# Recommendation tower with three cross layers: w1's rests split anew between GpSimd and VectorE, and w1's loads put later

## What was changed

GpSimd does the rests of chunks 7, 8 and 9 instead of 4 to 9, each ahead of one of the first three gathers of group 3; before, all six stood ahead of that group's gathers. VectorE does chunks 0 to 6: 3 behind x1_low(0), 4 and 5 ahead of tile 0, 6 inside it. On SyncE's queue the load of w1's second piece is issued behind w0's sum instead of ahead of the constants, and pieces 2 to 4 behind the arrival of the embeddings of group 0. ScalarE's order at the start is altered to match (x_rep ahead of w_hi of chunks 2 and 3, w_hi of chunks 4 and 5 behind x1_high, x0t_out and block_out(1)). The layer-0 pair products of group 3 start one chunk later.

```diff
--- before.py
+++ after.py
@@ -79,7 +79,7 @@
 
 
 
-FIRST_LAYER_SLOTS = (None, None, (-2, 2, 3), (0, 2, 5), (4, 3, 5), (0, 3, 6), (0, 3, 6))
+FIRST_LAYER_SLOTS = (None, None, (-2, 2, 3), (1, 2, 5), (4, 3, 5), (0, 3, 6), (0, 3, 6))
 
 
 def width(c):
@@ -299,13 +299,12 @@
         def w1_cols(c):
             return slice(c * PER * MAPS, min((c + 1) * PER, FIELDS) * MAPS)
 
-        DVE_LOW = 4
+        DVE_LOW = 7
 
         @block.sync
         def _(sp):
             sp.dma_start(ids_sb[:, :, :], ids_f).then_inc(s_ids, 16)
             sp.dma_start(w0_raw[:, :, :], w0ab).then_inc(s_w0, 16)
-            load_w1(sp, 1)
             consts = [(mask_sb[:, :], mask), (field_sel[:, :], fields),
                       (b0_col[:, :], b0.rearrange("(p a) -> p a", a=1)),
                       (b2_col[:, :], b2.rearrange("(p a) -> p a", a=1)),
@@ -337,9 +336,9 @@
 
 
             sp.wait_ge(s_w0sum, 1)
-            load_w1(sp, 2)
+            load_w1(sp, 1)
             sp.wait_ge(s_emb[0], 16 * GATHER_C[0])
-            for c in range(3, CHUNKS // 2):
+            for c in range(2, CHUNKS // 2):
                 load_w1(sp, c)
             for g in range(MOVED, 5):
                 store(g)
@@ -412,9 +411,9 @@
             pool.wait_ge(s_idx, 1)
             for q in range(GATHER_0[3]):
                 gather(q)
-            for c in range(DVE_LOW, CHUNKS):
-                w1_low(c)
             for q in range(GATHER_0[3], GATHER_EARLY):
+                if q - GATHER_0[3] + DVE_LOW < CHUNKS:
+                    w1_low(q - GATHER_0[3] + DVE_LOW)
                 gather(q)
             for tile in range(LAST):
                 sum_parts(tile)
@@ -517,14 +516,15 @@
             w1_high(0)
             w1_high(1)
             block_out(0)
+            rep_out(0)
             w1_high(2)
-            rep_out(0)
-            for c in range(3, 6):
-                w1_high(c)
+            w1_high(3)
             act.wait_ge(s_const, 16 * 5)
             x1_high(0)
             x0t_out(0)
             block_out(1)
+            w1_high(4)
+            w1_high(5)
             act.activation(b2_16[:, :], b2_col[:, :], ACT.Copy, scale=float(DIM)).then_inc(s_b2, 1)
             for tile in range(TILES):
                 g = GROUP_OF[tile]
@@ -843,19 +843,23 @@
             dve.memset(x0_t[:, :, :, FIELDS:COLS], 1.0).then_inc(s_set, 1)
             dve.wait_ge(s_w0, 16)
             dve.tensor_tensor(w0_sum[:, :], w0_raw[:, 0, :], w0_raw[:, 1, :], ALU.add).then_inc(s_w0sum, 1)
+            blocks_out(0)
             w1_low(0)
-            blocks_out(0)
             w1_low(1)
             for q in range(len(STEPS[0])):
                 pair_product(0, q)
             w1_low(2)
-            w1_low(3)
             dve.wait_ge(s_const, 16 * 5)
             x1_low(0)
+            w1_low(3)
             blocks_out(1)
+            w1_low(4)
+            w1_low(5)
             for tile in range(TILES):
                 for c in range(CHUNKS):
                     at = CHUNKS * tile + c
+                    if tile == 0 and c == 1:
+                        w1_low(6)
                     for h, slots in SLOTS:
                         if at == slots.x1_low:
                             x1_low(h)
```

## The computation

```python
e = jnp.stack([tbl_0[ids[:, 0]], ..., tbl_38[ids[:, 38]]], axis=1)   # (1024, 39, 16) fp32
x0 = xk = e
for idx, s in enumerate([128, 128, 128]):
    w = weights[idx].reshape(39, fk, s)               # fk = 39, 128, 128
    out = jnp.einsum('bid,bjd,ijs->bsd', x0, xk, w) + biases[idx][None, :, None]
    outs.append(out)
    xk = out
z = jnp.sum(jnp.concatenate(outs[1:], axis=1), axis=-1)              # (1024, 256)
h = jnp.concatenate([z, dense_ctx], axis=1)
h = jnp.maximum(h @ W_top1 + b_top1, 0.0)             # 272 x 512
h = jnp.maximum(h @ W_top2 + b_top2, 0.0)             # 512 x 256
y = h @ W_top3
```

## Where the time went without the edit

| | before |
|---|---|
| time, median of 3 runs | 202.09 us (201.82 to 202.85) |
| profiled execution | 202.28 us, span 200.5 us on the slowest core (195.0 to 200.5) |
| TensorE busy | 176.0 us (88%) |
| VectorE busy | 138.5 us (69%) |
| ScalarE busy | 126.4 us (63%) |
| GpSimd busy | 136.0 us (68%) |
| chain that ended last | TensorE 71%, GpSimd 12%, DMA 4%, another core or an unknown queue 3% |

### One profiled run, no edit

How to read it: one execution, slowest core, us unless ns; L and a number is a source line. 1 busy time by engine, 2 the same in 40 slices (tenths; PEclk the granted TensorE clock), 3 DMA queues, 4 the chain that set the end, 5 groups by cost and what they waited for, 6 DMA issues and landing times.

```text
span 200.5 us, 2930 instructions; the slowest of 8 cores (195.0 to 200.5 us)
## 1 busy us (share of the span) xinstructions
PE 176.0 (88%) x808; PEld 141.2 (70%) x808; DVE 138.5 (69%) x404; ACT 126.4 (63%) x428; POOL 136.0 (68%) x141
## 2 busy tenths in 40 slices
PE   0028499997499999999999999999999999998995
PEld 0028398785387777877777777787777887877994
DVE  1055245979159969987899887699995988896002
ACT  2042259764355778977677976789776999972012
POOL 2787547878888685895679788987866756680000
PEclk9999679999658999999999999999999999999999
DMA  5976152001560159982271001360000000000000
GB/s 105 257 182 203 20 131 82 11 5 30 109 182 3 29 113 256 313 296 54 69 206 44 4 2 27 103 189 0 0 0 0 3 2 0 2 2 0 3 0 0
DMA packets 7420, 15.22 MB, mean 76 GB/s; under 512 B 2722, under 2 KB 5077, under 8 KB 7276
## 3 DMA queue, kind: packets, MB, share of 16 engines
q1 hardware_dynamic: 5722, 14.04, 24.6%
q0 software_dynamic: 1408, 0.34, 2.3%
q10 hardware_dynamic: 274, 0.66, 1.2%
HBM read 14.46 MB, written 0.57 MB: 75 GB/s over the span
## 4 chain that ended last, share of the span: by engine, by line
PE 71%; POOL 12%; DMA 4%; issue 4%; another core or an unknown queue 3%; DVE 2%; ACT 2%; POOLq 0%; DVEq 0%; ACTq 0%
PE t_ps L586 16%; PE t_ps L587 15%; PE t_ps L588 15%; PE x_ps L598 9%; POOL emb L369 6%; POOL act_part L379 5%; PE sh_ps L668 4%; PE p_ps L623 4%; DMA emb<-table,idx 3%; PE sh_ps L612 1%; DMA ids_sb<-ids_f 1%; POOL w_lo L409 1%; ACT w_hi L429 1%; DVE dve_part L822 1%
## 5 line engine op out<-in xcount | busy, mean ns | idle before, releaser
L484 ACT ACTIVATE act_part<-t_ps,x_t 128x128 f32<-128x128 f32 x320 | 91.6, 375 | 39.7 <-PE t_ps L588 30.9
L822 DVE SCALAR_TENSOR_TENSOR dve_part<-t_ps,x_t,dve_part 128x128 f32<-128x128 f32 x272 | 76.9, 342 | 17.7 <-PE t_ps L588 16.2
L586 PE MATMUL t_ps<-w_hi,x_hi 128*128 128x512 f32 (+1 forms) x160 | 77.2, 483 | 4.1 <-DVE x_lo L778 3.6
L379 POOL TENSOR_TENSOR act_part<-act_part 128x256 f32<-128x256 f32 (+1 forms) x67 | 65.5, 978 | 20.9 <-DVE act_part L833 6.1
L587 PE MATMUL t_ps<-w_lo,x_hi 128*128 128x512 f32 (+1 forms) x160 | 63.8, 399 | 0.0
L588 PE MATMUL t_ps<-w_hi,x_lo 128*128 128x512 f32 (+1 forms) x160 | 63.8, 398 | 0.0
L369 POOL DMA_INDIRECT emb<-table,idx x44 | 49.0, 1114 | 14.4 <-issue 10.5
L586 PEld LDWEIGHTS t_ps<-w_hi,x_hi 128*128 128x128 f32 x160 | 31.1, 194 | 14.8 <-issue 5.0
L587 PEld LDWEIGHTS t_ps<-w_lo,x_hi 128*128 128x128 f32 x160 | 31.2, 195 | 9.4 <-issue 0.5
L588 PEld LDWEIGHTS t_ps<-w_hi,x_lo 128*128 128x128 f32 x160 | 30.9, 193 | 6.8
L598 PE MATMUL x_ps<-pair,w_sum 117*128 117x384 f32 (+2 forms) x98 | 31.1, 421 | 0.0
(11 more groups left out here) (69 smaller groups left out, 113.9 us busy)
## 6 DMA issues: line engine op xcount, KB each, us to landing
x_shift<-x_dram SPq DMA_DIRECT2D x4, 877.5 KB
w_sb<-L_rec_w SPq DMA_DIRECT2D x1, 2496.0 KB
p_sb<-L_rec_w SPq DMA_DIRECT2D x3, 512.0 KB
x_shift<-x_dram SPq DMA_DIRECT2D x4, 351.0 KB
wt_sb<-W_top SPq DMA_DIRECT2D x2, 512.0 KB
w_raw<-w0ab SPq DMA_DIRECT2D x1, 819.0 KB
emb<-table,idx POOLq DMA_INDIRECT x44
x_rep<-x_dram SPq DMA_DIRECT2D x4, 175.5 KB
```

The source lines that it names most:

```text
L379: pool.tensor_tensor(u[:, to:to + count, :], u[:, to:to + count, :], u[:, of:of + count, :], ALU.add).then_inc(s_sum, 1)
L484: ins = act.activation(act_part[:, tile % 2, PER * ACT_CHUNKS.index(c) + w, :], t_ps[:, (CHUNKS * tile + c) % BANKS, w * MAPS:(w + 1) * MAPS],
L586: pe.matmul(dst, hi, w1_hi[:, cols], start=True, stop=False)
L822: dve.scalar_tensor_tensor(out=acc, in0=src, scalar=x0, in1=other, op0=ALU.mult, op1=ALU.add).then_inc(s_acc, 1)
```

## A guess before measuring

The prediction took GpSimd's own instruction stream to bound the kernel where the change acts. Gains of 5 to 6 us there and 2 to 2.5 at the start overlap to 5 to 6 in all: 196.3 us, range 192.0 to 200.5.

## On the chip

The kernel now needs 1.4% less time.

The changed kernel takes 199.63 us (median of 19 runs, 196.77 to 201.87) against 201.89 us for the kernel before beside it (19 runs, 200.14 to 203.68): a ratio of 0.9863, 95% interval 0.9818 to 0.9909. It is faster by 1.4%, where 2.9% was forecast (196.3 us). The medians are of all executions; the ratio and its interval leave out those in which one half of the chip ended over 1% behind the other at a lower clock, or which took over 1.5% more than the fastest.

The account below looks back on a forecast made before the run.

Parts of the forecast that it names:

- GpSimd's own instruction stream bounds the start, and three rests fewer make it 5 to 6 us earlier: GpSimd ahead of group 3's gathers: wait of 3 plus 3.7 us of work replaces 12.7; gathers, sums, x_shift 5 to 6 us earlier.
- ScalarE waits 5.4 us with x_hi for what seems to be the constants; later loads of w1 give 2 to 2.5 us: At the start, until 21.80 us: w1's second load issued later lets the constants land sooner, a gain of 2 to 2.5 us.
- the forecast's side reason: At the start: with w1's second load issued later, perhaps the first gathers land sooner too, within the 2 to 2.5 us.
- The sum: Whole kernel: GpSimd's and the start's gains overlap, as TensorE coming sooner only waits longer for x2; 5 to 6 us in all.
- VectorE's three more rests cost nothing that counts: On VectorE: three more rests cost 3 x 0.68 = 2 us, where it has idle time.
- x_shift comes sooner, and VectorE's wait of 6.5 us for it goes: Fourth group: its gathers end sooner, so x_shift, for which VectorE waits 6.5 us, lands some 5 to 6 us earlier.
- TensorE gets less at x2, as it comes sooner and waits longer: First tile's x2: TensorE loses only 3.84 us there, so it gains less; the rest comes at x_shift and in the clock.
- The other side: Start: w1's second load lands after 20 us, w_hi delays x1_high, TensorE starts 2 us later: 204 us; chance of slower 0.07.

## Review

### Why the prediction was right in its direction and wrong in its size

The forecast was a gain of 5.8 us; 2.3 us came. The main cause of the measured outcome: the gain comes from moving w1's rests from GpSimd to VectorE (with that alone undone the kernel takes 204.0 us instead of 199.6), and it is cut to less than half because the time is that of the slowest of eight cores, and on that core TensorE's reports of layer 0 (the semaphore updates that tell ScalarE that its matmuls are done) still come late. Its first chunk of layer 1 starts at 22.03 us (before 22.78), where the seven others start at 16.9 to 19.7. The next slowest core took 194.5 us; with the 1.8 us that lie between a core's span and the time this is 196.3 us, an estimate of what the same execution would have taken without the late core, and it happens to be the forecast.

Three more measurements bear on it. With the six gathers of the third group held back until layer 0 had reported, no core of the traced execution was late, and the kernel took 197.2 us in the median of 5 runs, where the changed kernel on the same chip took 199.6 in that of 6, although the middle core became 2.6 us slower. With the pair products of group 3 at their old place, one traced execution had no core later than 18.60 us with x_hi, the rounded first-layer result that ScalarE writes, and took 196.8 us. And one of the six of the changed kernel took 194.2 us, with no core above 192.4. All three point the same way, but what the late reports cost in the median is not measured apart: executions of the changed kernel without them are too few, and with the gathers held TensorE does not wait for x2 either.

Step by step:

- **GpSimd's own instruction stream bounds the start, and three rests fewer make it 5 to 6 us earlier.** Right in kind, wrong in size on the core that counts. The step allowed the first rest 2 to 4 us of waiting for ScalarE's w_hi of chunk 7. It measured 7.24 us on the slowest core, and the second rest waits 2.18 us more: on ScalarE, w_hi (the rounded w1) of chunk 7 stands behind the scaling of the first chunk of layer 1, which starts late there, and that of chunk 8 behind the scaling of the third, which TensorE reaches at half clock (the granted clock is 0.63 of full in the stretch 20 to 25 us and 0.69 in 25 to 30 us). So the three rests that were taken off GpSimd, 3.7 us of work, mostly turned into waiting, and the last gather came 1.6 us earlier, x2 1.2. On core 4, one of the best, the wait is 0.61 us, x2 comes at 43.9 us instead of 49.7, and the span falls from 197.1 to 188.3 us.
- **ScalarE waits 5.4 us with x_hi for what seems to be the constants; later loads of w1 give 2 to 2.5 us.** This is the step that failed. The last recorded landing of the constants is at 12.85 us, nine microseconds before x_hi ran, and TensorE's turn of x0, which waits for the same constants, had run by then. What was missing was TensorE's report of its layer-0 matmuls: on the slowest core after, all four came at 20.80 to 20.96 us, 0.04 to 0.06 us apart, while the matmuls had ended by 19.1 us; on a core on time they came 0.22 to 0.45 us apart up to 17.32 us. The step gave 0.75 us. With the loads' order alone undone the kernel took 199.2 us: the slowest core did not feel the order (197.4 against 197.8 us), while the middle core lost 2.6 us. On a core on time the forecast's side reason held, that the first gathers land sooner: on core 4 VectorE's first operation on the embeddings starts at 11.52 us, before at 12.69. With the last three loads held until layer 0 had reported, the reports still came at 21.4 us.
- **One core stood for all.** The sum was made from the slowest core's rows and took each row's gain in full. Middle core 196.5 to 191.0 us: 5.5 us, what was forecast. That match is in part luck, for the sum lacked a term that is in it: before, VectorE's operation on group 1's embeddings stood 2.1 to 2.9 us beside GpSimd's rests on five of the eight cores, and TensorE waited 1.25 us for it on core 4; after, it takes 0.24 us on all. Slowest core 200.2 to 197.8 us: 2.4 us, what counts. The cores' spread went from 5.5 to 10.6 us in the profiled executions.
- **VectorE's three more rests cost nothing that counts.** No run tests it alone, and nothing contradicts it: VectorE is busy 4.7 us more, and TensorE is full behind 55 us but for the wait told below.
- **x_shift comes sooner, and VectorE's wait of 6.5 us for it goes.** Right. It landed at 54.09 us on the slowest core, before at 56.96, and the wait is gone.
- **What the forecast left out:** the diff also starts the pair products of group 3 one chunk later. That made a new wait of 1.19 us ahead of that group's first chunk, on all cores. With the old slot the wait went away, and VectorE waited 4.21 us for x_shift instead; the time stayed (199.5 us). A price, but one that can't be had back there.
- **TensorE gets less at x2, as it comes sooner and waits longer.** Right: it waits 2.92 us on the slowest core, before 3.84, and 2.9 us on three more, whose first chunk starts 2.4 to 3.2 us sooner.
- **The sum on the slowest core.** The x2 product starts 1.23 us earlier (51.81 against 53.04 us). The half clock behind it lasts 3.4 us instead of 10.2, so that the last chunk of group 2 starts 4.17 us earlier (70.50 against 74.67 us). The new wait leaves 2.79 of it (group 3's first chunk at 72.67 against 75.46 us), and the span is 2.9 us shorter. From here on TensorE is full and carries this to the end, as forecast.
- **The other side did not come.** The loss was to come from w1's second load landing behind 20 us. It landed at 12.4 to 16.8 us.

What stays open is how the gathers hold the reports back. With GpSimd's six gathers held back, none of 16 cores in two traced executions was late; with them in place, each of eight traced executions had one to four late cores, 20 of 64, by 0.5 to 4.2 us. That ties the late reports to the gathers, with only two executions on the one side, and w1's last three loads are not the cause. Whether it is the gathers' transfers, the semaphore updates that they end with, or GpSimd's own work on them is not told apart, and neither is why only cores of one half of the chip are late, cores 0 to 3 on one chip and 5 to 7 on another. A kernel that keeps GpSimd busy in some other way did not settle it, since its memsets blocked VectorE ahead of layer 0. That TensorE is idle in that gap is shown by twelve matmuls put there that nothing uses: they took 2.76 us, and the first chunk started no later (22.76 us).

### What to carry to other kernels

Where the time is that of the slowest of several cores, cost a change on that core and on a middle one: 5.5 us on the middle core were worth 2.4. Before a wait named "remote" is explained, look up when each thing that it could be waiting for arrived; here one look at the constants' landing (12.85 us) would have shown that they were not it, and left the 2 to 2.5 us without a reason on the slowest core. Work taken off an engine is a gain only up to its next wait: ask when the first thing behind it is ready on the core that is late.

### What the runs showed of the hardware

- **An engine's reports can come late and in a bunch.** TensorE's layer-0 steps, 0.22 to 0.45 us each, were reported at 20.80, 20.86, 20.92 and 20.96 us, and once at 19.40, 21.61, 21.67 and 21.71 us, on cores whose GpSimd was issuing gathers, while its last matmul had ended near 19.0 and 19.2 us; the profile calls such a wait "remote", although both ends are on the same core.
- **VectorE's tensor_scalar stood still beside a row of GpSimd operations.** Its 0.40 us for two became 5.34 us beside four tensor_tensor of GpSimd (4.94 us together) and 3.31 us beside six memsets (2.88 us), and ended with the row in both cases. With four rests in a row it did not always last so long: on two other cores of that execution, where VectorE's operation began 0.08 us behind a rest, each of its two parts stood for one rest only (1.3 us instead of 0.24). The Trainium skill, page "SBUF — State Buffer", section "Who interferes with whom", says that tensor_scalar can use the port pair shared with GpSimd, and that whoever comes second "fully blocks". The two short cases agree with it. In the long ones VectorE's record begins 0.2 to 0.35 us ahead of GpSimd's row and it stood all the same, through the whole row and not one operation; no run here shows why.
- **The clock came back sooner when TensorE had work in the gap.** With twelve bf16 matmuls in the gap, the half clock behind the late start lasted 3.4, 0 and 0 us on the three late cores; without them, in the changed kernel on the same chip, 6.8, 3.4 and 3.4 us on the same cores, in one execution of each. On the first chip it lasted 6.8 us on the slowest core (21.3 to 28.1 us). In the windows of the slowest core after (window, its length, busy time and instructions of PE, PEld, DVE, ACT, POOL, granted clock, DMA share, GB/s) it was full, then 0.63, then 0.69:

```profile
15.00:20.00 5.00, 4.11 (x25) 3.99 (x24) 2.04 (x5) 1.15 (x2) 3.11 (x4) 1.00 0.97 357
20.00:25.00 5.00, 2.97 (x8) 2.42 (x9) 2.46 (x6) 3.11 (x11) 0.00 (x0) 0.63 0.21 64
25.00:30.00 5.00, 5.00 (x24) 4.65 (x24) 3.30 (x9) 2.46 (x9) 2.27 (x2) 0.69 0.59 135
```

and full throughout on core 4, which was on time:

```profile
20.00:25.00 5.00, 5.00 (x35) 4.46 (x34) 4.24 (x13) 4.67 (x16) 4.16 (x4) 1.00 0.14 23
```
